# Light matrices folded and four light row chunks normalised during the attention stage, and heavy casts held until x has landed

### What is the reference?

```python
h = _layernorm(x) * (1 + ca) + sa                 # ca, sa, ga, cb, sb, gb: rows made from L0_c @ L0_wmod
x = x + ga * attn(h)                              # cross-cumsum attention, 16 heads, value and output weights
h = _layernorm(x) * (1 + cb) + sb                 # this is "h" of the light and heavy stages
# feed-forward: a light one for all rows, a heavy one for 1024 routed rows
light_out = gelu(rms_norm(h, light_gamma) @ light_w1 + light_b1) @ light_w2 + light_b2     # 1024 -> 512 -> 1024
scores = coor_descent(h @ routing_token, ...)     # 50 iterations
sel_scores, sel_idx = top_k(scores, 1024)
heavy_out = scatter(gelu(rms_norm(h[sel_idx], heavy_gamma) @ heavy_w1 + heavy_b1) @ heavy_w2 + heavy_b2)   # 1024 -> 4096 -> 1024
x = x + gb * (light_out + heavy_out)
```

### Which lines change?

- The eight heavy casts (L347 to L350 of the kernel before) wait on the POOL queue until all chunks of x have landed.
- The light matrices are loaded after the fourth modulation product into room that later holds x chunks 21 to 24, folded on VectorE during attention chunks 7, 9 and 10, written to new DRAM tensors d_lw1 and d_lw2 as bf16, and read back over the value weights after the last value projection. The loads of x chunks 21 to 24 wait for those writes instead of for the fourth modulation product.
- Light chunks 0 to 3 get their second layer norm and rms norm during attention chunks 24 to 28, all through the one tile `h2` and the one row tile `outbf`, each with a spill to d_h. Chunks 0 to 2 are read back from d_h into the tiles that the light transposes read; chunk 3 stays in `outbf`.
- Fewer places for routing steps stand ahead of the light loop (8 places for 18), and DIG_SLOT follows from that: 11 for 10.
- The semaphores of the wq loads are shared by two, those of OW by all four. `jkA`, the dump of the second-variance pass, moves to `big1`.

```diff
@@ -117,6 +117,8 @@
     d("c_rrow", [128, 128]); d("c_ncrow", [128, NCH]); d("c_lists", [128, 256])
     d("y", [N, D], kind="ExternalOutput")
     d("d_h", [N, D], BF16, kind="Internal")
+    d("d_lw1", [128, 4096], BF16, kind="Internal")
+    d("d_lw2", [128, 4096], BF16, kind="Internal")
     d("d_hw1", [D, DH], BF16, kind="Internal")
     d("d_hw2", [DH, D], BF16, kind="Internal")
 
...
@@ -178,11 +180,12 @@
     obf = T["ob2"].bitcast(F32)
     T["argc"], T["v_sv"], T["v_cvv"] = obf[:, 0:256], obf[:, 256:512], obf[:, 512:768]
     T["rtb"] = T["h2"]
+
     T["lb2gb"] = T["cvt"][0:1, :]
     T["hb2b"] = T["h2x"].bitcast(BF16)[0:1, 0:1024]
     bigh = T["big1"].bitcast(BF16)
     T["t1"], T["t2"] = bigh[:, 0:1024], bigh[:, 1024:2048]
-    T["jkD"], T["jkA"] = bigh[:, 2048:3072], T["outbf"]
+    T["jkD"], T["jkA"] = bigh[:, 2048:3072], bigh[:, 3072:4096]
     T["lb2f"] = T["big1"][0:1, 1024:2048]
     T["h2t"] = (T["h2"], T["h2x"])
     T["cvA"] = T["cvt"][:, 0:512]
...
@@ -191,7 +194,8 @@
 
     T["v_lw1b"] = T["WVb"][:, 0:4096]
     T["v_lw2b"] = T["WVb"][:, 4096:8192]
-    T["hl"] = (T["outbf"], T["hbf"], T["hT"], T["outT"])
+    T["hl"] = (T["hbf"], T["hT"], T["outT"], T["outbf"])
+    T["lwa"] = (xv(4096, 2048).bitcast(BF16), xv(6144, 2048).bitcast(BF16))
     T["hTg"] = (T["OWb"][:, 0:4096], T["OWb"][:, 4096:8192])
     big = T["big1"].bitcast(BF16)
     T["gTl"] = (big[:, 0:2048], big[:, 2048:4096])
...
@@ -271,6 +275,7 @@
     for c in range(4):
         load_x(c)
     e.wait_ge(S["modf"], 1)
+    e.dma_start(T["hcol"], T["lghgF"]).then_inc(S["lg"], 16)
     for c in range(4, 8):
         load_x(c)
     e.wait_ge(S["wga"], 64)
...
@@ -280,27 +285,40 @@
     e.wait_ge(S["mod_mm"], 2)
     for c in range(NEARLY, NEARLY + 4):
         load_x(c)
-    e.wait_ge(S["mod_mm"], 4)
-    for c in range(NEARLY + 4, NEARLY + 8):
-        load_x(c)
+    for k in range(2):
+        e.wait_ge(S["lwf"], 8 + 4 * k)
+        e.dma_start(T["d_lw1" if k == 0 else "d_lw2"], T["lwa"][k]).then_inc(S["lw1s" if k == 0 else "lw2s"], 16)
+        e.wait_ge(S["lw1s" if k == 0 else "lw2s"], 16)
+        for c in range(NEARLY + 4 + 2 * k, NEARLY + 6 + 2 * k):
+            load_x(c)
     e.wait_ge(S["mod_mm"], 6)
     e.wait_ge(S["folded"], 8)
     for c in range(NEARLY + 8, NCH - 1):
         load_x(c)
     e.wait_ge(S["gbb"], 1)
     load_x(NCH - 1)
-    e.dma_start(T["hcol"], T["lghgF"]).then_inc(S["lg"], 16)
+    def spill(n):
+        e.wait_ge(S["hh"], n + 1)
+        e.dma_start(T["d_h"][n * 128:(n + 1) * 128, :], T["hl"][n % 4] if n >= 4 else T["outbf"]).then_inc(S[f"sp{n % 4}"], 16)
+
+    for n in range(4):
+        spill(n)
+    e.wait_ge(S["hn_tp"], NCH)
+    e.wait_ge(S["sp0"], 16)
+    e.dma_start(T["hbf"], T["d_h"][0:128, :]).then_inc(S["rl0"], 16)
+    e.wait_ge(S["vals"], NCH)
+    e.wait_ge(S["sp1"], 16)
+    e.dma_start(T["hT"], T["d_h"][128:256, :]).then_inc(S["rl1"], 16)
+    e.wait_ge(S["o_b"], NCH)
+    e.wait_ge(S["sp2"], 16)
+    e.dma_start(T["outT"], T["d_h"][256:384, :]).then_inc(S["rl2"], 16)
     e.wait_ge(S["s1"], NCH)
     e.wait_ge(S["sq2"], NCH)
     e.dma_start(T["lb2f"], T["lb2"]).then_inc(S["lb2"], 16)
     e.dma_start(T["lists"], T["c_lists"]).then_inc(S["iota"], 16)
     e.dma_start(T["jsh"], T["c_jsh"]).then_inc(S["jsh"], 16)
 
-    def spill(n):
-        e.wait_ge(S["hh"], n + 1)
-        e.dma_start(T["d_h"][n * 128:(n + 1) * 128, :], T["hl"][n % 4]).then_inc(S[f"sp{n % 4}"], 16)
-
-    for n in range(8):
+    for n in range(4, 8):
         spill(n)
     for c in range(NCH):
         if c + 8 < NCH:
...
@@ -318,7 +336,7 @@
 
 def pool_program(e, T, S):
     for s8 in range(8):
-        e.dma_start(T["wq"][s8], T["wmod"][s8 * 128:(s8 + 1) * 128, 0:2048]).then_inc(S[f"wq{s8}"], 16)
+        e.dma_start(T["wq"][s8], T["wmod"][s8 * 128:(s8 + 1) * 128, 0:2048]).then_inc(S[f"wq{s8 // 2}"], 16)
     e.dma_start(T["idb"], T["c_id"]).then_inc(S["consts_pool"], 16)
     e.dma_start(T["Ub"], T["c_U"]).then_inc(S["consts_pool"], 16)
     e.dma_start(T["ones1b"], T["c_ones1"]).then_inc(S["consts_pool"], 16)
...
@@ -338,22 +356,23 @@
     load_mod("ga", 2)
     for k in range(4):
         e.dma_start(T["OWb"][:, k * 2048:(k + 1) * 2048].rearrange("p (s o) -> p s o", s=2),
-                    T["OW"][k * 256:(k + 1) * 256, :].rearrange("(s p) o -> p s o", p=128)).then_inc(S[f"ow{k}"], 16)
+                    T["OW"][k * 256:(k + 1) * 256, :].rearrange("(s p) o -> p s o", p=128)).then_inc(S["ow"], 16)
     e.wait_ge(S["modf_mm"], 1)
     load_mod("cb", 4)
     load_mod("sb", 3)
     e.wait_ge(S["ga_mm"], 2)
     load_mod("gb", 5)
+    e.wait_ge(S["mod_mm"], 4)
+    e.dma_start(T["lwa"][0].rearrange("p (s o) -> p s o", s=8),
+                T["lw1"].rearrange("(s p) o -> p s o", p=128)).then_inc(S["lw1r"], 16)
+    e.dma_start(T["lwa"][1].rearrange("p (s o) -> p s o", s=4),
+                T["lw2"].rearrange("(s p) o -> p s o", p=128)).then_inc(S["lw2r"], 16)
+    for k in range(NXS):
+        e.wait_ge(S["x", k], 16 * (NCH // NXS))
     for p in range(4):
         e.dma_start(T["d_hw1"][p * 256:(p + 1) * 256, :], T["hw1"][p * 256:(p + 1) * 256, :]).then_inc(S["cast1"], 16)
     for p in range(4):
         e.dma_start(T["d_hw2"][p * 1024:(p + 1) * 1024, :], T["hw2"][p * 1024:(p + 1) * 1024, :]).then_inc(S["cast2"], 16)
-
-    e.wait_ge(S["vals"], NCH)
-    e.dma_start(T["v_lw1b"].rearrange("p (s o) -> p s o", s=8),
-                T["lw1"].rearrange("(s p) o -> p s o", p=128)).then_inc(S["lw1"], 16)
-    e.dma_start(T["v_lw2b"].rearrange("p (s o) -> p s o", s=4),
-                T["lw2"].rearrange("(s p) o -> p s o", p=128)).then_inc(S["lw2"], 16)
 
     def inv_norm(n):
         j = n % 2
...
@@ -364,12 +383,18 @@
         e.wait_ge(S["kn_a"], n + 1)
         e.tensor_tensor(T["knc"][:, j:j + 1], T["n2g"][:, j:j + 1], T["kcol"][:, 3:4], ALU.pow).then_inc(S["kn"], 1)
 
-    inv_norm(0)
+    for n in range(4):
+        inv_norm(n)
+    e.wait_ge(S["vals"], NCH)
+    e.wait_ge(S["lw1s"], 16)
+    e.wait_ge(S["lw2s"], 16)
+    e.dma_start(T["v_lw1b"], T["d_lw1"]).then_inc(S["lw1"], 16)
+    e.dma_start(T["v_lw2b"], T["d_lw2"]).then_inc(S["lw2"], 16)
     e.wait_ge(S["car"], NCH - 1)
     e.wait_ge(S["cum"], NCH)
     e.dma_start(T["onesqb"], T["c_usq"][:, 0:128]).then_inc(S["usq"], 16)
     e.dma_start(T["usqb"], T["c_usq"][:, 128:256]).then_inc(S["usq"], 16)
-    for n in range(1, 9):
+    for n in range(4, 9):
         inv_norm(n)
     for n in range(9, NCH):
         inv_norm(n)
...
@@ -460,9 +485,7 @@
         e.wait_ge(S["mean2"], c + 1)
         if c > 0:
             e.wait_ge(S["sq2"], c)
-        if c >= NCH - 2:
-            e.wait_ge(S["hn_tp"], NCH)
-        e.activation(T["jkA"] if c < NCH - 2 else T["hbf"], xrow(T, c), AF.Square, bias=T["nm"][:, c:c + 1],
+        e.activation(T["jkA"], xrow(T, c), AF.Square, bias=T["nm"][:, c:c + 1],
                      accum_out=T["vc"][:, c:c + 1]).then_inc(S["sq2"], 1)
 
     def second_rstd(k):
...
@@ -488,26 +511,23 @@
         e.wait_ge(S["h2b"], n + 1)
         if n >= 2:
             e.wait_ge(S["kn_a"], n - 1)
-        if n == 0:
-            e.wait_ge(S["sq2"], NCH - 2)
-        if n == 1:
-            e.wait_ge(S["hn_tp"], NCH)
-            e.wait_ge(S["sq2"], NCH)
-        if n == 2:
-            e.wait_ge(S["vals"], NCH)
-        if n == 3:
-            e.wait_ge(S["o_b"], NCH)
+        if 1 <= n < 4:
+            e.wait_ge(S[f"sp{n - 1}"], 16)
         if n >= 4:
             e.wait_ge(S[f"sp{n % 4}"], 16 * (n // 4))
             e.wait_ge(S["l_tp"], n - 3)
-        e.activation(T["hl"][n % 4], T["h2t"][j], AF.Square, scale=1.0 / 32.0,
+        tile = T["h2t"][j] if n >= 4 else T["h2"]
+        row = T["hl"][n % 4] if n >= 4 else T["outbf"]
+        e.activation(row, tile, AF.Square, scale=1.0 / 32.0,
                      accum_out=T["n2c"][:, j:j + 1]).then_inc(S["n2"], 1)
 
     def norm_scale(n):
         j = n % 2
         e.wait_ge(S["kn"], n + 1)
         e.wait_ge(S["n2"], n + 1)
-        e.activation(T["hl"][n % 4], T["h2t"][j], AF.Identity,
+        tile = T["h2t"][j] if n >= 4 else T["h2"]
+        row = T["hl"][n % 4] if n >= 4 else T["outbf"]
+        e.activation(row, tile, AF.Identity,
                      scale=T["knc"][:, j:j + 1]).then_inc(S["hh"], 1)
 
     def mod_copy(k):
...
@@ -531,6 +551,8 @@
             second_var(c - 2)
         if c == 20:
             second_rstd(0)
+        if PRE_AT < c <= PRE_AT + 4:
+            norm_sq(c - PRE_AT - 1)
         if c + 1 < NCH:
             normed(c + 1)
         if c == 1:
...
@@ -541,22 +563,20 @@
             heads_out(c - 1)
         if c + 1 < NCH:
             turned(c + 1)
+        if PRE_AT < c <= PRE_AT + 4:
+            norm_scale(c - PRE_AT - 1)
         if MOD_AT <= c < MOD_AT + 6:
             mod_copy(c - MOD_AT)
     second_var(NCH - 2)
     heads_out(NCH - 1)
-    norm_sq(0)
     second_var(NCH - 1)
     second_rstd(1)
-    norm_scale(0)
     e.wait_ge(S["s1"], NCH)
```

(95 more changed lines are left out.)

### What did one profiled run look like?

How to read it: one execution, slowest core, us unless ns; L and a number is a source line. 1 busy time by engine, 2 the same in 40 slices (tenths; PEclk the granted TensorE clock), 3 DMA queues, 4 the chain that set the end, 5 groups by cost and what they waited for, 6 DMA issues and landing times.

```text
span 1011.0 us, 15140 instructions; the slowest of 8 cores (1003.1 to 1011.0 us)
## 1 busy us (share of the span) xinstructions
PE 775.5 (77%) x4674; PEld 382.2 (38%) x4674; DVE 540.3 (53%) x1401; ACT 371.5 (37%) x720; POOL 87.9 (9%) x142
## 2 busy tenths in 40 slices
PE   1642879985447989989725577678998999999995
PEld 1621334443224444444412223223434444444442
DVE  2447586883338888877756788888632011000000
ACT  1311345542224564554445645545712320034100
POOL 6202000000000000000021101111122000100001
PEclk9997789999768999999966797979997999999998
DMA  9999999999995000000241125654578301310033
GB/s 175 166 201 227 205 153 127 116 121 118 122 148 158 2 1 1 2 1 1 37 79 42 72 106 180 206 177 151 215 215 255 113 1 21 42 21 1 1 41 42
DMA packets 32976, 102.78 MB, mean 102 GB/s; under 512 B 5377, under 2 KB 6657, under 8 KB 32386
## 3 DMA queue, kind: packets, MB, share of 16 engines
q0 software_dynamic: 17728, 58.99, 37.3%
q1 hardware_dynamic: 14978, 42.80, 12.3%
q10 hardware_dynamic: 192, 0.02, 0.0%
HBM read 108.34 MB, written 46.14 MB: 153 GB/s over the span
## 4 chain that ended last, share of the span: by engine, by line
PE 51%; DVE 19%; issue 14%; another core or an unknown queue 5%; DMA 5%; ACT 2%; DVEq 1%; POOL 1%; ACTq 0%; POOLq 0%
PE pX L1318 6%; PE pCR L1318 5%; PE pX L1185 5%; PE pCR L1185 5%; DMA WVb<-WV 5%; PE pVA L1143 4%; PE pVB L1145 4%; PE pCA L1333 3%; PE pVA L1333 3%; PE pCB L1334 3%; PE pVB L1334 3%; DVE cvt L939 2%; DVE p1s L632 1%; PE pT L1115 1%
## 5 line engine op out<-in xcount | busy, mean ns | idle before, releaser
L1143 PE MATMUL pVA<-WVb,hT 128*128 128x512 bf16 x256 | 100.1, 391 | 0.3 <-DVE big L947 0.3
L1145 PE MATMUL pVB<-WVb,hT 128*128 128x512 bf16 x256 | 100.0, 391 | 0.0
L1185 PE MATMUL pX<-OWb,ob 128*128 128x512 bf16 x256 | 65.5, 402 | 18.1 <-DVE OWb L856 15.9
L455 ACT ACTIVATE crbf<-kk 128x16 bf16<-128x16 f32 x32 | 6.9, 216 | 181.6 <-DVE kk L901 181.6
L1318 PE MATMUL pX<-OWb,x 128*128 128x512 bf16 x256 | 62.2, 387 | 1.6 <-DVE OWb L1071 1.6
L1185 PE MATMUL pCR<-OWb,ob 128*128 128x512 bf16 x256 | 62.1, 386 | 0.0
L1081 DVE TENSOR_TENSOR h<-pVA,Rb 128x512 f32<-128x512 f32 x4 | 2.8, 692 | 109.0 <-PE pVB L1336 109.0
L1318 PE MATMUL pCR<-OWb,x 128*128 128x512 bf16 x256 | 60.8, 380 | 0.0
L620 ACT ACTIVATE WVb<-pX,hcol 128x512 bf16<-128x512 f32 x16 | 11.0, 687 | 98.8 <-PE pX L1318 98.8
L808 DVE BATCH_NORM_STATS2 bn<-x 128x6 f32<-128x512 f32 x32 | 22.0, 687 | 47.2 <-DMA x<-x_in 46.5
L1185 PEld LDWEIGHTS pX<-OWb,ob 128*128 128x128 bf16 x256 | 25.9, 102 | 52.2 <-issue 25.0
(11 more groups left out here) (329 smaller groups left out, 1852.6 us busy)
## 6 DMA issues: line engine op xcount, KB each, us to landing
x<-x_in SPq DMA_DIRECT2D x32, 512.0 KB, 25.3
d_hw<-hw POOLq DMA_DIRECT2D x8, 2048.0 KB, 162.0
y<-x SPq DMA_DIRECT2D x32, 512.0 KB, 4.3
x<-d_hw POOLq DMA_DIRECT2D x8, 2048.0 KB, 14.2
x<-wmod POOLq DMA_DIRECT2D x24, 512.0 KB, 53.6
d_h<-ob SPq DMA_DIRECT2D x16, 256.0 KB, 2.1
WVb<-WV POOLq DMA_DIRECT2D x4, 512.0 KB, 39.9
OWb<-OW POOLq DMA_DIRECT2D x4, 512.0 KB, 72.0
```

Source lines behind the costliest of these rows:

```text
L1143: e.matmul(T["pVA"], T["hT"][:, j * 128:(j + 1) * 128], T["WVb"][:, j * 1024: j * 1024 + 512], start=(j == 0), stop=(j == 7))
L1145: m = e.matmul(T["pVB"], T["hT"][:, j * 128:(j + 1) * 128], T["WVb"][:, j * 1024 + 512: (j + 1) * 1024], start=(j == 0), stop=(j == 7))
L1185: m = e.matmul(T[bank], T["outT"][:, j * 128:(j + 1) * 128], T["OWb"][:, j * 1024 + half * 512: j * 1024 + half * 512 + 512], start=(j == ...
```

### How fast was the old version?

| | us |
|---|---|
| time, median of 3 runs (range) | 1011.52 (1011.21 to 1011.69) |
| the profiled execution's own time | 1012.8 |
| its span, slowest core (all cores) | 1011.0 (1003.1 to 1011.0) |
| TensorE busy | 775.5 (77%) |
| VectorE busy | 540.3 (53%) |
| ScalarE busy | 371.5 (37%) |

### Did it help?

Faster: a run takes 4.0% less time than it did.

The changed kernel takes 971.41 us against 1011.61 us in the same call: a ratio of 0.9597, 95% interval 0.9575 to 0.9619, 40 us less. On a second chip it took 967.46 us against 1010.21 us, ratio 0.9584 (0.9562 to 0.9606). The profiled execution has a span of 971.0 us on its slowest core and 953.8 to 966.8 us on the others. (In some executions the cores of one die run at a lower clock and take longer; the ratios leave these out, the medians do not, and without the one such execution of four the changed kernel took 969.6 to 972.9 us.)

The account below looks back on a forecast made before the run. It took VectorE's waits for x to bound the attention, and VectorE's work, later partly TensorE, the light stage, with the heavy stage unchanged. 1011.5 - 35 - 22 = 954 us, 8 times in 10 between 930 and 985 us.

Parts of the forecast that it names:

- 35 us in the attention: Attention, 200 to 320 us of the span: attention ends about 35 us earlier, from 44 us back less added VectorE work.
- 22 us in the light stage: Light stage: 22 us gained from spared VectorE work and an earlier first matmul, which overlap; TensorE later paces part.
- holding them gives back 44 of the 46.5 us that VectorE waited: Attention: holding the casts until x is in memory returns 44 us of VectorE's 46.5 us wait for three x chunks.
- the 25.3 us: Attention: time a chunk of x takes to land with the heavy casts queued, 25.3 us.
- The folds cost 7 us of VectorE in the attention: Attention: light folds cost VectorE 2.19 us for the first matrix and four times about 1.21 us for the second.
- The four early chunks cost 2 us: Last attention chunks: two VectorE passes of 1.29 us per early chunk mostly fit in spare room, so 2 us.
- the unlikely case: New in-order waits on VectorE and ScalarE meet a full queue: some 70 us lost, about 1025 us; slower had chance 0.04.
- The first light matmul starts 15 us sooner: Start of the light stage: with folds and four normalised chunks done, the first matmul starts some 15 us sooner.
- 15 us of work spared: Light stage: VectorE is spared 7 us of folds and about three chunks, 8 us.
- Slower would need the new waits to meet a full queue: VectorE's fold waits for light matrices, ScalarE's square for the previous spill: some 70 us could be lost, about 1025 us.
- the sign: Whole kernel: faster with chance 0.94, within 0.2% 0.02, slower 0.04.

### Why was the prediction right, and which terms were off?

The main cause of the gain is the hold of the heavy casts until x has landed. Added alone to the kernel before, it gave a ratio of 0.9581 (0.9525 to 0.9637), within noise the same as the whole change (0.9597 and 0.9584 on two chips). Taken alone out of the changed kernel, it turned the gain into a loss: 1.0141 (1.0096 to 1.0185). The early light work shortens the handover (from the last residual of the attention to the first of the light stage), but about all that it gives is paid back elsewhere; whether it costs or gains a few microseconds in the end is inside the intervals. Placed two attention chunks later, clear of the casts, it does pay: the ratio was then 0.9467 (0.9441 to 0.9493).

The forecast was 954 us, 57 us less than before, from 35 us in the attention and 22 us in the light stage. Measured were 971.4 us, 40 us less: 24 us and 15 us (and about 1 us in the heavy stage). Point by point:

- *The casts slow the loads of x; holding them gives back 44 of the 46.5 us that VectorE waited.* Right. With the hold alone the attention's last residual started 46.6 us earlier and no wait for x was left. The median landing of an x chunk fell from 25.3 to 12.0 us there. As a price the 25.3 us was too low, since that median takes in the chunks that no cast ran beside: four chunks issued at 137 to 139 us of the kernel before landed at 181.72, 217.31, 252.65 and 287.77 us, one in about 35 us.
- *The folds cost 7 us of VectorE in the attention.* Nearly right: the passes of the folds take 2.19 and twice 2.36 us, 6.9 us in all, and the attention lost 4.2 us by chunk 9 (the lag on the kernel before grew from 1.5 to 5.7 us), since VectorE had some room.
- *The four early chunks cost 2 us, since VectorE takes no statistics then.* This is the step that failed. They cost 16.5 us on the slowest core, 10.6 to 19.3 us over the eight. I had priced VectorE's passes and not the chain through ScalarE and the spill. All four chunks go through one row tile, so the square of a chunk waits until the row of the chunk before is in DRAM. The first of these writes was issued at 396.10 us, beside the last of the casts, and landed 17.04 us later, against a median of 2.1 us; ScalarE stood 11.0 us for it. TensorE stood too, idle from 405 to 414 us, and its granted clock, 1.00 from 388 to 405 us while it was busy, was 0.50 in the 9 us from 411 us on, the lower of its two levels. Placing the early chunks two attention chunks later, past the casts' end, gave 11.8 us back (0.9467 against 0.9584 on the same chip) and left 5.2 us for the work itself. The forecast had named this wait as the way to lose, and put it in the unlikely case; it came true once, for 11 us. Postponing the casts is what set it up: the last of them landed at 412.8 us, in the kernel before at 317.3 us.
- *The first light matmul starts 15 us sooner.* Right: counted from the last output projection it came after 20.7 us (481.10 to 501.83), before after 38.3 us (505.09 to 543.42), 17.6 us sooner.
- *The light stage gains 22 us in all.* Only 15.1 us, from the last residual of the attention to the last of the light stage (250.5 to 235.5 us). The forecast had 15 us of work spared and a first matmul 15 us sooner, said that the two overlap, and gave no working for the 22 us. The first residual of the light stage gained 20.8 us, but 16 of the 147 routing steps stood ahead of the loop over the chunks for 36 before, the digit search began one slot later, and the loop's 32 slots, one for each chunk, took 194.5 us for 188.75. About 2 us of that loss is common to the cores (median 190.6 us for 188.4); the rest is of the slowest core, whose granted clock over the slots was 0.89, where the other seven had 0.91 to 0.95 and took 189.8 to 191.1 us. Why its clock was lower there is not shown. With four routing steps for two at each of the eight places ahead of the loop, the slots took 186.4 us against 191.1 us on the slowest cores of one chip, and the kernel 4.2 us less (963.27 against 967.46 us). So part of what the shortened handover no longer held had moved into the loop.
- *Slower would need the new waits to meet a full queue, some 70 us lost, 1025 us.* That case is real, and the hold is what prevents it: without the hold, the writes of the folded matrices took 42 us and, behind two chunks of x, 110 us for 4.2 us, VectorE waited 69.5 us for x, and the time was 1023.3 us. That this is near the 1025 us is in part chance: the 70 us were counted on top of a gain that did not come in full.

On queues the Trainium skill, page "DMA: Bandwidth & Descriptors", section "Queues, rings and completion order", says that each DMA engine takes turns between the queues that have work, one packet at a time. The traces agree: from 183 to 216 us of the kernel before, the queue of the casts moved 129 packets and SyncE's 128. Such turns are not equal shares: those packets took 92.3% and 5.9% of the engines' time. What a transfer on SyncE's queue costs beside the casts seems to go with its packets more than with its bytes: those 128 packets in 33 us were 0.46 MB of x, and without the hold 144 packets in 42 us (192 to 234 us) were the 1 MB of the first folded matrix. No run here varied the packets alone. The second folded matrix and the two chunks of x ahead of it, 2 MB, took about 111 us (235.94 to 346.80), 19 GB/s, where the window 200 to 330 us of that run shows 124 GB/s in all.

The order of events, the sign and the larger half of the sum were right; the 17 us that the forecast promised too much are the 14.5 us of the early chunks and the 7 us of the light stage, less some 5 us by which the hold and the folds did better than forecast.

### What carries over to other kernels?

Before moving work ahead, look at what saturates the queue beside the stage that waits: two lines that held a bulk transfer back until the needed loads had landed gave as much as the whole change here, 40 us. A bulk transfer that is moved collides somewhere else, so put any small transfer that an in-order engine waits for (a spill through a single buffer) after its end: that gave 11.8 us here. A place before its start, or a second buffer, should serve as well, but neither was measured. And when a prologue is shortened, count the filler work that it held: what no longer fits there goes into the loop (16 steps put back ahead of it gave 4.2 us).

### What did the runs show that I had not expected?

Beside a full cast queue a write takes many times what it takes alone. 256 KB took 17.04 us for 2.1 us, landing 0.3 us after the last cast; 1 MB took 42.35 us for 4.2 us. Loads of x fared no better there, one chunk of 0.5 MB in about 35 us, and the median of 25.3 us that I took as a measure hid this.

The casts themselves lost nothing by being held. From the first issue to the last landing they took 154 us with the hold alone (210.8 to 364.8 us) and in the whole change (258.4 to 412.8 us), against 233 us in the kernel before (84.2 to 317.3 us), where they shared the engines with loads of x and of weights. With no transfer waiting beside them the attention kept TensorE busy 116 of 127 us at the full clock.
